# Two transformer blocks on one core: gated projections with tokens on the partitions

## The diff under test

The output projection and the second MLP product take the activations as the stationary operand and the weights as the moving one, so their result has tokens on the partitions, and `turn_gate` is gone. The gate must then be there by token: one product computes the gate rows of all 32 sequences, they are stored to a scratch array in DRAM, and four transfers a layer read them back, each repeating a row on 32 partitions. GpSimd multiplies these gates by the output bias (`gain`) and adds the result to the residual (`base`) ahead of the product's arrival; VectorE multiplies the product by the gate (`gate`) and adds it (`res`), in four of the sixteen cases GpSimd adds it (`res_pool`). The order of the steps is new throughout. Which pair of a chunk is transposed in the softmax differs in one chunk of layer 1, which needs two more weight blocks. The normalization moves between VectorE and GpSimd in some chunks, the constants go to GpSimd, one memset to ScalarE, the negated mean is gone, and the attention norm of layer 1 reads PSUM in another order.

```diff
@@ sync (DMA issue)
+            def rows_out_of(layer, _, __):
+                sp.wait_ge(rows_ready, nth("rows_add", layer, 0))
+                sp.dma_start(gate_rows[layer].rearrange("b (t n) -> t b n", t=TILES),
+                             gates[:, layer]).then_inc(rows_out[layer], 16)
+            def spread(layer, _, __):
+                sp.wait_ge(rows_out[layer], 16)
+                for b in range(SEQ_PER_TILE):
+                    sp.dma_start(by_token[QUAD * b:QUAD * (b + 1), layer].rearrange("p t n -> p (t n)"),
+                                 gate_rows[layer, b:b + 1].broadcast_to([SEQ, TILES * 2 * P])).then_inc(spread_in[layer], 16)
...
@@ gpsimd
+            def gain(layer, c, _):
...
+                pool.tensor_tensor(add_token[:, layer, tiles], by_token[:, layer, tiles],
+                                   b_token[:, layer].unsqueeze(1).broadcast_to([P, CT, 2 * P]),
+                                   ALU.mult).then_inc(added_ready, 1)
+            def base(layer, c, part):
...
+                tokens = x_tok[:, CT * c:CT * (c + 1)]
+                pool.tensor_tensor(tokens, tokens, rows_of_tokens(add_token, layer, c, part),
+                                   ALU.add).then_inc(base_ready, 1)
+            def res(layer, c, part):
...
+                pool.tensor_tensor(tokens, tokens, by_tile(gated[:, c]), ALU.add).then_inc(pool_x_updated, 1)
...
@@ vector
-                dve.scalar_tensor_tensor(by_seq(gated[:, c]), by_seq(bank_of(*writer)[:, 0:CW]),
-                                         column((B_FF2 if part else B_O)[layer]),
-                                         ada_of(layer, 3 * part + GATE, c), ALU.add,
-                                         ALU.mult).then_inc(dve_taken, 1)
+                dve.tensor_tensor(by_tile(gated[:, c]), by_tile(bank_of(*writer)[:, 0:CW]),
+                                  rows_of_tokens(by_token, layer, c, part), ALU.mult).then_inc(dve_taken, 1)
...
-                dve.tensor_tensor(tokens, tokens, bank_of("turn_gate", layer, c, part)[:, 0:CW],
-                                  ALU.add).then_inc(x_updated, 1)
+                dve.tensor_tensor(tokens, tokens, by_tile(gated[:, c]), ALU.add).then_inc(x_updated, 1)
...
@@ tensor
-                pe.matmul(dst[:, 0:CW], w[layer][:, W_O:W_O + P], src, start=True, stop=True).then_inc(vec_ready, 1)
-            def turn_gate(layer, c, part):
-                dst = free_bank("turn_gate", layer, c, part)
-                pe.wait_ge(dve_taken, dve_nth("gate", layer, c, part))
-                turn_tiles(dst, lambda t: gated[:, c, P * t:P * (t + 1)], vec_ready)
+                for t in range(CT):
+                    last = pe.matmul(dst[:, P * t:P * (t + 1)], src[:, P * t:P * (t + 1)], w[layer][:, W_O:W_O + P],
+                                     start=True, stop=True)
+                last.then_inc(vec_ready, 1)
...
-                    last = pe.matmul(dst[:, 0:CW], w[layer][:, at:at + P], hidden[:, c, f],
-                                     start=f == 0, stop=f == FF[layer] - 1)
+            for t in range(CT):
+                for f in range(FF[layer]):
+                    at = W_FF2[layer] + P * f
+                    last = pe.matmul(dst[:, P * t:P * (t + 1)], hidden[:, c, f, P * t:P * (t + 1)],
+                                     w[layer][:, at:at + P], start=f == 0, stop=f == FF[layer] - 1)
```

More of the change, by code:

```diff
@@ L34 @@
 PAIRS = GROUPS // PAIR
-TURNED = ((0,), (0,))
-ON_PE = ()
+TURNED = (
+    (0, 0, 0), (0, 1, 0), (0, 2, 0), (0, 3, 0), (1, 0, 0), (1, 1, 0), (1, 2, 1), (1, 3, 0),
+)
 ON_POOL = (
-    (0, 0, 1), (0, 1, 1), (0, 2, 1), (0, 3, 1), (1, 0, 1), (1, 1, 1), (1, 2, 1), (1, 3, 1),
+    (0, 2, 1), (0, 3, 0), (1, 0, 0), (1, 0, 1), (1, 1, 1), (1, 2, 0), (1, 3, 1),
+)
+RES_POOL = (
+    (0, 0, 0), (0, 2, 1), (0, 3, 1), (1, 2, 1),
 )
@@ L47 @@
 B_ADA = (BIAS0, BIAS0 + 6)
[L48 to L52, removed]
+B_FF1 = (BIAS0 + 12, BIAS0 + 16)
+B_QK = BIAS0 + 18
+ROW_BV0 = BIAS0 + 22
 VEC_COLS = ROW_BV0 + HEADS
-W_ADA, W_MASKED, W_PLAIN, W_V = 0, 6 * P, 7 * P, 8 * P
+W_ADA, W_QK, W_V = 0, 6 * P, 8 * P
 W_O, W_FF1 = 9 * P, 10 * P
 W_FF2 = tuple(W_FF1 + f * P for f in FF)
-W_COLS = tuple(W_FF2[n] + FF[n] * P for n in range(2))
+W_MORE = tuple(W_FF2[n] + FF[n] * P for n in range(2))
@@ L61 @@
 SHIFT, SCALE, GATE = 0, 1, 2
+HALF = P // 2
 PLACES = (
     {
[L69 to L85, removed]
@@ L95 @@
[L95 to L103, removed]
@@ L115 @@
-        "ff2": {0: (32.77, 37.22, 42.33, 47.78)},
-    },
-    {
[L118 to L158, removed]
@@ new lines @@
+        "silu": {0: (4.37,)},
+        "consts": {0: (3.9,)},
+        "cond": {0: (5.2,), 1: (5.54,)},
+        "ada": {0: (5.84,), 1: (8.28,)},
+        "rows_of": {0: (6.24,)},
+        "rows_add": {0: (7.44,)},
+        "rows_out": {0: (8.4,)},
+        "spread": {0: (11.5,)},
+        "more": {0: (4.9,)},
+        "gain": {0: (18.09, 24.04, 19.29, 27.02)},
+        "stat": {0: (3.72, 6.02, 6.79, 7.9), 1: (22.26, 27.31, 32.27, 37.86)},
+        "aggr": {0: (4.23, 7.76, 7.3, 8.46), 1: (22.9, 27.95, 32.78, 38.37)},
@@ new lines @@
+        "rstd": {0: (4.58, 8.35, 7.64, 9.04), 1: (23.34, 29.21, 34.09, 40.4)},
+        "hat": {0: (5.32, 9.12, 8.6), 1: (24.08, 29.99, None, 41.15)},
+        "turn_hat": {0: (6, 9.8, 9.29, 14.69), 1: (25.07, 30.91, 35.95, 41.9)},
+        "mod": {0: (6.45, 10.25, 9.73, 15.18), 1: (25.84, 31.48, 36.4, 42.37)},
+        "shift": {0: (6.97, 10.77, 11.35, 15.7), 1: (26.43, 32.31, 38.04, 43)},
+        "base": {0: (20.48, 25.84, 21.73, 31.11), 1: (25.23, 31.71, 35.81, 43.58)},
+        "masked": {0: (8.11, 11.79, 12.69, 20.68)},
@@ new lines @@
+        "mask": {0: (8.76, 12.44, 15.61, 21.33)},
+        "plain": {0: (8.56, 12.24, 16.8, 21.93)},
+        "copy": {0: (10.21, 14.47, 17.45, 22.78)},
+        "v": {0: (7.67, 13.14, 17.25, 22.38)},
+        "copy_v": {0: (8.3, 15.31, 17.88, 23.7)},
+        "move_v": {0: (9, 15.73, 18.3, 27.23)},
+        "scores": {0: (10.79, 15.05, 20.08, 23.45), 1: (11.19, 15.49, 19.68, 26.18)},
+        "max": {0: (11.52, 15.78, 21.02, 24.6), 1: (12.15, 16.41, 20.42, 28.44)},
+        "diag": {0: (12.34, 16.6, 22.34, 28.21)},
@@ new lines @@
+        "shifted": {0: (13.67, 18.12, 24.05, 29.44)},
+        "exp_turned": {0: (14.81, 19.23, 25.16, 32.84)},
+        "sub": {1: (12.88, 17.27, 21.65, 29.38)},
+        "exp": {1: (13.89, 18.18, 23.12, 32.26)},
+        "turn": {1: (14.57, 19.01, 25.23, 32.94)},
+        "pv": {0: (16.09, 21.22, 26.78, 34.01)},
+        "inv": {0: (17.01, 22.64, 27.69, 34.88)},
+        "norm": {0: (17.88, 23.04, 28.09, 35.27)},
+        "fold": {0: (18.35, 23.7, 29.04, 35.74)},
+        "proj": {0: (19.14, 25.64, 30.46, 36.26)},
@@ new lines @@
+        "gate": {0: (19.8, 26.36, 31.11, 36.91), 1: (33.55, 38.77, 44.19, 50.03)},
+        "res_pool": {0: (21.14,), 1: (None, None, 44.78, 50.57)},
+        "ff1": {0: (28.84, 35.5, 39.66, 43.95),
+                1: (27.94, 33.02, 39.21, 44.63),
+                2: (27.49, 34.72, 40.11, 45.08),
+                3: (28.39, 33.47, 38.76, 46.62)},
+        "gelu": {0: (30.2, 36.15, 40.31, 44.6),
+                 1: (30.59, 34.95, 39.87, 45.28),
+                 2: (29.42, 35.73, 40.77, 45.73),
+                 3: (29.81, 35.34, 39.41, 47.27)},
@@ new lines @@
+        "ff2": {0: (31.15, 36.71, 42.13, 47.97)},
+        "res": {0: (None, 26.85, 31.82, 37.4), 1: (34.04, 39.47)},
+        "hat_pool": {0: (None, None, None, 9.79), 1: (None, None, 34.84)},
+    },
+    {
+        "cond": {0: (22.98,), 1: (25.3,)},
+        "ada": {0: (23.52,), 1: (26.18,)},
+        "rows_of": {0: (17.69,)},
+        "rows_add": {0: (18.69,)},
+        "rows_out": {0: (20.8,)},
+        "spread": {0: (23.23,)},
+        "gain": {0: (29.91, 38.62, 32.9, 41.8)},
+        "stat": {0: (34.5, 39.93, 45.44, 51.23), 1: (61.8, 65.54, 70.91, 72.28)},
+        "aggr": {0: (36.08, 40.44, 45.95, 51.74), 1: (62.6, 66.89, 71.68, 72.79)},
+        "rstd": {0: (36.42, 41.1, 46.56, 52.08), 1: (62.94, 67.23, 72.02, 73.13)},
+        "hat_pool": {0: (37.16, None, 47.3), 1: (64.64, 67.97, None, 73.87)},
+        "turn_hat": {0: (38.53, 44.4, 49.79, 55.54), 1: (66.06, 69.1, 73.61, 74.9)},
+        "mod": {0: (39.13, 44.85, 50.39, 56.19), 1: (67.37, 69.69, 74.15, 75.35)},
+        "shift": {0: (39.82, 45.98, 51.17, 56.71), 1: (68.85, 70.21, 74.75, 75.93)},
+        "base": {0: (45.38, 44.18, 49.18, 53.81), 1: (65.62, 69.43, 76.51, 75.33)},
+        "masked": {0: (41.45, 47.52, 52.13, 58)},
+        "mask": {0: (42.1, 48.17, 52.78, 58.66)},
+        "plain": {0: (41, 47.07, 53.27, 57.55)},
+        "copy": {0: (41.66, 47.73, 54.6, 58.2)},
+        "v": {0: (40.56, 51.69, 55.77, 59.98)},
+        "copy_v": {0: (41.2, 52.35, 56.41, 61.05)},
+        "move_v": {0: (41.62, 52.77, 56.83, 61.48)},
+        "scores": {0: (45.62, 51.09, 56.7, 61.87), 1: (46.02, 52.67, 56.3, 62.3)},
+        "max": {0: (46.36, 51.88, 57.77, 62.74), 1: (46.99, 53.64, 57.14, 63.37)},
```

(153 more changed lines are left out.)

172 lines of the change are left out of this document (76 added, 96 removed).

## What the kernel has to compute

```python
ada = silu(c) @ w_ada + b_ada            # per sequence: 6 x 128
shift1, scale1, gate1, shift2, scale2, gate2 = split(ada, 6)
h = ln(x) * (1 + scale1) + shift1
q, k, v = split(h @ w_qkv)               # 16 heads of 8 channels
a = softmax(q k^T * scale) v             # within a sequence of 32 tokens
x = x + gate1 * (a @ w_o + b_o)
h2 = ln(x) * (1 + scale2) + shift2
x = x + gate2 * (gelu(h2 @ w1 + b1) @ w2 + b2)   # w1 to 512 features in block 0, 256 in block 1
```

## The kernel as it stood

| | |
|---|---|
| time, median of three runs | 88.77 us (88.77 to 89.97) |
| profiled execution | 89.69 us, span 87.9 us |
| TensorE busy (products / weight loads) | 80.9 / 61.6 us |
| VectorE busy | 69.2 us |
| ScalarE busy | 44.5 us |
| GpSimd busy | 38.6 us |
| TensorE's share of the chain that ended last | 80% |

### One profiled run, no edit

One profiled execution on the slowest core, in us unless ns is written; L12 is line 12 of the kernel. 1 busy time (PEld: TensorE's weight loads), 2 busy tenths in 40 slices (PEclk: granted clock), 3 DMA queues, 4 the chain that ended last, 5 costly groups with the idle time before them and its releaser, 6 DMA issues.

```text
span 87.9 us, 3550 instructions
## 1 busy us (share of the span) xinstructions
PE 80.9 (92%) x1462; PEld 61.6 (70%) x1462; DVE 69.2 (79%) x215; ACT 44.5 (51%) x94; POOL 38.6 (44%) x65
## 2 busy tenths in 40 slices
PE   5979799999989999999999999999999598999960
PEld 5958586785859578887887975786865284686730
DVE  5399987696998999769845978799999889767160
ACT  4300818974670594162594889396940470431600
POOL 7337456140466272439740451812409118687000
PEclk9999999999999999999999999999999999999997
DMA  1999611021211000000000020110111000000303
GB/s 23 348 309 310 250 34 40 12 58 34 58 24 34 17 7 0 0 0 7 0 4 0 0 57 18 30 45 17 45 50 41 0 7 4 0 0 7 109 11 119
DMA packets 3712, 4.68 MB, mean 53 GB/s; under 512 B 752, under 2 KB 3184, under 8 KB 3696
## 3 DMA queue, kind: packets, MB, share of 16 engines
q1 hardware_dynamic: 3552, 4.33, 15.7%
q10 hardware_dynamic: 144, 0.12, 0.4%
HBM read 2.74 MB, written 0.52 MB: 37 GB/s over the span
## 4 chain that ended last, share of the span: by engine, by line
PE 80%; DVE 6%; DMA 3%; issue 3%; POOL 3%; ACT 2%; DVEq 0%; POOLq 0%
PE work L793 13%; PE work L801 12%; PE slot L723 10%; PE slot L743 9%; PE work L696 9%; PE work L679 9%; PE work L761 6%; PE work L782 5%; PE work L706 4%; DMA x_tok<-x_dram 3%; PE work L673 3%; ACT masked_T L451 2%; DVE x_tok L629 1%; POOL x_hat L414 1%; DVE stats L533 1%
## 5 line engine op out<-in xcount | busy, mean ns | idle before, releaser
L484 ACT ACTIVATE hidden<-work,vec 128x256 f32<-128x256 f32 x24 | 10.8, 473 | 15.3 <-PE work L793 15.3
L407 POOL TENSOR_TENSOR rstd<-mean_var,half_neg 128x2 f32<-128x2 f32 x16 | 11.1, 699 | 14.0 <-DVE mean_var L538 13.7
L430 POOL TENSOR_TENSOR x_mod<-x_mod,ada 128x256 f32<-128x256 f32 x16 | 9.9, 616 | 14.0 <-DVE x_mod L555 14.0
L422 POOL TENSOR_TENSOR diag<-vec,row_max 128x512 f32<-128x512 f32 x8 | 8.4, 1049 | 12.8 <-DVE row_max L564 12.8
L793 PE MATMUL work<-x_mod,w 128*128 128x256 f32 x48 | 13.5, 393 | 0.1
L621 DVE SCALAR_TENSOR_TENSOR gated<-work,vec,ada 128x256 f32<-128x256 f32 x16 | 7.6, 478 | 5.0 <-PE work L801 4.4
L801 PE MATMUL work<-hidden,w 128*128 128x256 f32 x48 | 11.5, 380 | 0.0
L723 PE MATMUL slot<-masked_T,plain_T 32*32 32x128 f32 x512 | 10.7, 274 | 0.3 <-ACT probs_T L469 0.3
L451 ACT ACTIVATE masked_T<-work,vec 128x256 f32<-128x256 f32 x16 | 6.3, 489 | 8.9 <-PE work L696 8.9
L793 PEld LDWEIGHTS work<-x_mod,w 128*128 128x128 f32 x48 | 8.2, 189 | 2.2 <-issue 0.8
L743 PE MATMUL slot<-diag,one_quad 32*32 32x256 f32 x128 | 8.9, 381 | 0.9 <-issue 0.9
(11 more groups left out here) (60 smaller groups left out, 137.0 us busy)
## 6 DMA issues: line engine op xcount, KB each, us to landing
v_own<-v_tok SPq DMA_DIRECT2D x32, 36.0 KB, 2.3
w<-weights_dram SPq DMA_DIRECT2D x2, 384.0 KB, 5.1
w<-weights_dram SPq DMA_DIRECT2D x1, 576.0 KB, 6.0
x_tok<-x_dram SPq DMA_DIRECT2D x4, 128.0 KB, 3.4
out_dram<-x_tok SPq DMA_DIRECT2D x4, 128.0 KB, 2.1
w<-weights_dram SPq DMA_DIRECT2D x2, 192.0 KB, 5.1
w<-weights_dram SPq DMA_DIRECT2D x1, 320.0 KB, 6.8
vec<-vectors_dram ACTq DMA_DIRECT2D x1, 118.0 KB, 3.1
```

The source lines that it names most:

```text
L407: pool.tensor_tensor(rstd[:, c], mean_var[:, c, :, 1], half_neg[:], ALU.pow).then_inc(rstd_ready, 1)
L422: pool.tensor_tensor(diag[:, c, pair].rearrange("p (n q) -> p n q", q=SEQ), eye.unsqueeze(1).broadcast_to([P, PAIR * CT * HPG, SEQ]), row_ ...
L430: pool.tensor_tensor(by_seq(x_mod[:, c]), by_seq(x_mod[:, c]), ada_of(layer, 3 * part + SHIFT, c), ALU.add).then_inc(mod_ready, 1)
L484: act.activation(hidden[:, c, f], bank_of("ff1", layer, c, f)[:, 0:CW], GELU[layer], bias=column(B_FF1[layer] + f)).then_inc(act_taken, 1)
```

## Timing with the edit

New time over old: 1.0775, so slower.

The change takes 96.3 us (median of four runs, 96.09 to 100.42) against 89.25 us before. The ratio is 1.0775, 95% interval 1.0656 to 1.0894. The forecast was 86.0 us.

The account below looks back on a forecast made before the run. The prediction took TensorE to bound the kernel: 88.8 us, less 3.5 for transposes, less 0.2 for the uncovered last one, plus 0.9 for GpSimd lateness, gives 86.0 us, range 84.3 to 88.3.

Parts of the forecast that it names:

- Most of GpSimd's new work lies beside TensorE's; 0.9 us for lateness: GpSimd's added products and adds, 20.7 us, mostly run beside TensorE's work; shifts or diagonals sometimes coming later cost 0.9 us.
- strongest way to the other side: GpSimd's new work delays shifts and diagonals; a quarter shows, 5.2 us against 3.7 gained, giving 90.3 us; slower: chance 0.12.
- VectorE loses work and does not take TensorE's place: VectorE loses eight negations, constants, one memset and four residual adds, so it does not become the bound; no time counted.
- The negation counted as a gain: Eight negations of the mean leave VectorE, listed among its lost work, with no separate time given.
- TensorE's work falls by 3.5 us, and the time with it: Sixteen transposes of the gated product vanish from TensorE, 0.22 us each, together 3.5 us off the time.
- the swapped products cost no more: Output projection and second MLP product: half the columns, twice the instructions, still 0.22 us per 128 columns; no gain or loss.
- The rows land well before they are needed: The gate rows read back from DRAM scratch arrive well before the first gate needs them; no cost counted.

## Afterwards

### Why the prediction was wrong

The main cause of the 7 us is the bias work that the change puts on GpSimd. In a kernel whose second layer uses the gate rows of the first, so that the second layer's gate transfers are not made, the time was 96.1 us with the bias work and 90.8 us without it, 5.3 us less (4.5 us between two traces with the same start). With an adding normalization in both it was 93.7 and 89.7 us. The second cause is the subtracting normalization on GpSimd: with an add in its place the change took 93.5 us and not 96.3, though single runs lie 5 us apart. Without bias work and those transfers the same edit was worth 90.8 - 89.7 = 1.1 us, and there the ranges of the runs overlap.

**Most of GpSimd's new work lies beside TensorE's; 0.9 us for lateness.** This step failed. The prediction put the work at 20.7 us, about 59 us in all; it was 24.6 us (1.27 us for each product of gate and bias and 0.73 us for each add, where 1.05 and 0.62 us were taken), and 67.4 us in all with the slower normalization. More important than the size was the place: the prediction set 59 against the whole span of 88 us. But the first gates are there at 19.5 us, and from 40 to 60 us GpSimd was busy for 18.5 of 20 us. In an ordered queue that full, the shifts, powers and normalizations that TensorE needs stand behind bias products that nobody needs yet: those of layer 1 began at 32.9 to 49.5 us, and the first of them was read at 52.8 us. The chain of waits went from 80% TensorE to 35% GpSimd; without the second layer's transfers it was 37% with the bias work and 9% without. The prediction named this as its strongest way to the other side, with 5.2 us for a quarter of the work, and gave a slower kernel a chance of 0.12. That 5.3 us were measured is luck in the number: the quarter was a guess, the 5.3 us hold VectorE's blocking too, and the time was 96.3 and not the 90.3 us of that way, as the gain counted against it did not come and the subtraction cost more.

**VectorE loses work and does not take TensorE's place.** VectorE lost instructions but not time: 70.2 us busy, 69.2 before. Normalizations and adds of VectorE that fell beside a gate-times-bias product took up to 1.3 us where they take 0.34 and 0.43 us alone; one such normalization held TensorE for 1.27 us. With the adding normalization, leaving out those products alone took VectorE's normalizations from 544 to 357 ns in the mean. How the 5.3 us divide between queue and blocking stays open, because that run was hit by a stop of TensorE of 1.69 us.

**The negation counted as a gain.** Dropping the negated mean saves VectorE eight operations of 155 ns, 1.2 us. The price was not looked for: the mean is now subtracted on GpSimd, and 128 columns take 802 ns with a subtraction and 447 ns with an addition of the same operands. With the addition the fourteen normalizations took 6.8 us of GpSimd's queue and not 11.1 us, and the time fell by 2.8 us.

**TensorE's work falls by 3.5 us, and the time with it.** The transposes are gone and the swapped products cost no more (1.80 us against 1.73 for the second MLP product), as forecast. Still, with bias work, slow normalization and second transfers all taken out, the kernel took 89.7 us, 0.999 of the kernel before. There TensorE is busy for 78.8 us of a span of 87.9, against 80.9 of 87.9 before: 2.1 us less work and not 3.5, and 2.1 us more idle time. So the forecast gain was not hidden by GpSimd alone: even the lightest form of the change showed none. Where the idle time comes from stays open. The chain of that run has 25% VectorE where the kernel before has 6%, and TensorE stood for 1.9 us in it with nothing in the profile to wait for, 0.9 us before. That VectorE's attention steps in layer 1 now end last is a reading of the chain; no run changed them, and none gave the new products the old order of the steps.

**The rows land well before they are needed.** They landed at 19.45 us, and GpSimd had already waited 1.75 us for them. It is not the main cause: the kernel that took 90.8 us gets these rows the same way. What it costs by itself is not shown: with rows that needed no computing the time was 95.8 us against 96.3, but that made GpSimd's first product only 0.85 us earlier, and TensorE had a stop of 1.81 us in that trace.

**What was in nobody's sum.** The 1 MB of gate rows for layer 1 can stop TensorE. With the bias work gone and these transfers in place, TensorE stood for 3.90 us and went on 1.44 us after a packet of the instruction queue had come through behind them, and the time stayed at 96.1 us; without them it was 90.8 us. In the change as it stands they cost nothing measurable (96.3 us with them, 96.1 without); that GpSimd holds TensorE back anyway is the likely reason, but was not tested by itself. Taking out the main cause alone looked like a failure.

### What to carry to other kernels

Judge the load that goes to a helping engine against the stretch in which it must be done and against its order, not against the span: GpSimd at 72% of the span was at 92% for 20 us, with urgent work behind work that could wait. When an operand is dropped or a form changed "for free", look for the price of the new form on that engine, as here 802 against 447 ns. When taking out one suspect changes nothing, look for a new wait in the trace before the suspect is cleared: the bias work was worth 0.2 us with the second transfers in place and 5.3 us without.

### What the hardware showed that was not expected

On GpSimd a two-step operation (`tensor_scalar`, float32) on 128 columns takes 802 ns when it starts with a subtraction and 447 ns when it starts with an addition of the same operands. TensorE's instructions seem to come over the DMA engines like the data: with those engines full for 4 us, one packet of the instruction queue started only behind the data, and TensorE stood for 3.90 us; in four traces with a stop at this place it went on 1.44 to 1.52 us after the end of such a packet. One of the four had no large transfer near it (a stop of 1.28 us), so a packet can be late for other reasons. Gate-times-bias products on GpSimd stretched VectorE operations that read SBUF to 1.3 us, while GpSimd normalizations left a VectorE add at 0.41 us.
